# Opening of a graph-attention kernel: h normalised before the weights are waited for, key and query weights carried once, the first adjacency tile in two halves, constants and beta behind the first scores

## The chip, the cores and the metric

The kernel runs on all 8 cores of one Trainium2 chip, one graph of the batch on each core, with no traffic between cores. The metric is the device time of the slowest core in microseconds (us); lower is better. Cores 0 to 3 lie on one die and 4 to 7 on the other.

## The reference

x is 8 x 1024 x 64, adj is 8 x 1024 x 1024 with entries of 0 or 1 (about 1 in 128 set). For each graph:

```
h = maximum(layernorm(x), 0)
q, k, v = h @ Wq + bq, h @ Wk + bk, h @ Wv + bv        # 8 heads of 64
scores = q @ k.T / 8 + edge_bias[adj]
scores = leaky_relu(scores, 0.2), and -1e9 where adj == 0
out = x + (softmax(scores) @ v, heads side by side) @ Wp + bp
```

Only neighbours count, so the kernel gathers the few keys that a group of 16 queries can see instead of computing 1024 x 1024 scores.

## The kernel before

**Tiling.** The 1024 rows are 8 tiles of 128. A tile has 8 groups of 16 queries (GPT) and 4 pairs of groups (PPT), so there are 32 pairs (PAIRS). For each tile, `count`, `rank`, `mark` and the two `gather` functions make a one-hot table of the neighbours from the adjacency tile, which has a half by query (index 0) and a half by key (index 1), and pick at most 32 keys of each 128 for each group.

**Folding.** Scores are h times a folded matrix per head. `fold_scores` multiplies query by key weights on TensorE; ScalarE's `high_weights` and VectorE's `low_weights` split the result in two float32r parts, and `fill_q` multiplies both with the transposed h (`h_stack`). `fold_bias` gives the bias of q, `fold_constants` the constant of a head, `fill_beta`, `pick_beta` and `sum_beta` a per-query term (beta), and `fold_output` the constant of the output and the column sums of h. `fold_values` and `value_weights` do the same for value and output weights.

**Order.** Each engine has its own program, written out by hand: an opening, and then `for s in range(FIRST, LAST): step(s)` with s from -3 to 41. Within a step each stage works on another pair; its lag is a constant (`Y` = 3, `TURN` = 4 and so on, `COUNT` and `RANK` for the next tile's table, `LOAD` for the issue of an adjacency tile). Engines wait for one another by semaphores alone. In step s, TensorE writes scores(s) and VectorE reads them in `take_scores` (L1482); two score banks alternate.

**Queues.** SyncE issues x in two halves, then the first part of the weights with Wq and Wk each stored twice side by side (516 KB, `wts_in`), the bias rows, the second part of the weights (386 KB, `values_in`) and x again for the residual. GpSimd issues the adjacency tiles with a cast from int32 to bf16 (adj_bf, 512 KB as written): tile 0 at once, tiles 1 and 2 about 4 us later, tile 3 in step -1.

**Around the change.** VectorE normalises x (L1650 to L1682); ahead of the reciprocal (L1668) it waits for the weights, to copy the bias columns `bq_two`. TensorE begins with 11 filler matmuls (L950), waits for the weights, folds the scores, counts tile 0 and only then transposes h. VectorE makes beta's first half just before step -3. These lines show VectorE's wait:

```
            dve.wait_ge(wts_in, 16)
            for a, rows in enumerate(both):
                nc.vector.tensor_copy(bq_two[rows, :, a], bq_col[rows, :]).then_inc(bq_ready, 1)
            nc.vector.tensor_tensor(both_halves[:, :], ident[:, D:P], ident[:, 0:D], ALU.add)
            dve.wait_ge(std_ready, 1)
            nc.vector.reciprocal(row_rstd, row_std).then_inc(rstd_ready, 1)
```

## Time and profile before

| what | value |
|---|---|
| median of 3 runs | 148.36 us (147.27 to 148.64) |
| profiled execution, its own time | 148.39 us |
| its span on the slowest core (core 6) | 146.6 us (cores: 143.0 to 146.6) |
| TensorE matmul busy | 125.8 us, 86% |
| VectorE busy | 116.4 us, 79% |
| ScalarE busy | 95.9 us, 65% |
| GpSimd busy | 86.8 us, 59% |

The span runs from the first to the last instruction of a core. The profiled execution's own time is 1.8 us longer than the span; what lies around the span is taken as unchanged. A busy share is an average over an opening that waits for transfers and a loop in which several engines are nearly full, so each is read by stretch.

### The profile page before, as it was taken

The numbers are of one execution on the slowest core, as the hardware profiler recorded it, in microseconds if no ns is written. First come the engines' busy times: TensorE is split into PE (matmuls) and PEld (weight loads), VectorE is DVE, ScalarE is ACT, GpSimd is POOL, SyncE is SP. The second block draws the span as 40 slices with busy tenths as digits, with TensorE's granted clock in tenths as the row PEclk, the third lists the DMA queues.
The fourth block names the chain that finished last, engine by engine and source line by source line (L and its number), as shares of the span: only waits on it lengthen the run. The fifth ranks groups of instructions, "written<-read, shape, count | busy, mean of one in ns | idle before, by whom it ended". The sixth has DMA issues, their size and how long they took to land.

```text
span 146.6 us, 4092 instructions; the slowest of 8 cores (143.0 to 146.6 us)
## 1 busy us (share of the span) xinstructions
PE 125.8 (86%) x1349; PEld 112.5 (77%) x1349; DVE 116.4 (79%) x476; ACT 95.9 (65%) x266; POOL 86.8 (59%) x157
## 2 busy tenths in 40 slices
PE   7606979995988698999978999999999999999950
PEld 2106859884967687999868989999999999999650
DVE  1706478996999999998999888899989798997510
ACT  3333368995898368978958298889929976425400
POOL 6910101397886989898988977687852734541000
PEclk9999999999999999999999999999999999999995
DMA  5799940035042007200520270000000000000001
GB/s 87 137 176 198 205 164 7 0 44 106 0 89 60 0 0 104 46 0 4 88 55 4 19 129 22 0 0 4 2 8 17 0 2 0 4 5 18 2 12 26
DMA packets 3086, 6.77 MB, mean 46 GB/s; under 512 B 1266, under 2 KB 1522, under 8 KB 3058
## 3 DMA queue, kind: packets, MB, share of 16 engines
q0 software_dynamic: 1152, 4.19, 17.1%
q1 hardware_dynamic: 1906, 2.24, 6.3%
q8 instruction: 13, 0.21, 0.6%
q14 instruction: 15, 0.12, 0.3%
HBM read 9.84 MB, written 0.79 MB: 72 GB/s over the span
## 4 chain that ended last, share of the span: by engine, by line
PE 44%; DVE 25%; DMA 11%; issue 7%; POOL 5%; ACT 3%; SPq 1%; DVEq 0%; POOLq 0%
PE bank L1137 12%; DMA wts<-weights 7%; DVE w L1482 6%; PE bank L1120 6%; DMA adj_bf<-adj_both 4%; DVE onehot L1446 4%; PE bank L1156 4%; DVE w L1511 4%; PE bank L1027 3%; PE bank L1058 2%; PE bank L1092 2%; PE bank L1144 2%; PE bank L1090 2%; PE bank L1093 2%; POOL a_line L880 2%
## 5 line engine op out<-in xcount | busy, mean ns | idle before, releaser
L880 POOL TENSOR_SCALAR a_line<-w,a_bias 128x256 f32<-128x256 f32 x64 | 35.6, 556 | 21.7 <-DVE a_bias L1615 16.7
L1137 PE MATMUL bank<-nat_sb,pt 128*128 128x65 f32 x256 | 34.0, 276 | 2.4 <-DVE o_norm L1504 2.3
L1511 DVE SCALAR_TENSOR_TENSOR w<-w,shift,a_line 128x256 f32<-128x256 f32 x64 | 34.1, 536 | 0.6 <-POOL a_line L880 0.6
L1137 PEld LDWEIGHTS bank<-nat_sb,pt 128*128 128x128 f32 x256 | 31.1, 192 | 2.9 <-issue 2.8
L1482 DVE TENSOR_SCALAR_CACHE_REDUCE w<-bank 128x256 f32<-128x256 f32 x64 | 24.3, 416 | 1.6 <-PE bank L1093 1.5
L1092 PE MATMUL bank<-t_sb,q_hi 128*128 128x256 f32 x64 | 23.2, 365 | 0.0
L1284 ACT ACTIVATE t_sb<-bank 128x512 fp32r<-128x512 f32 x32 | 19.2, 608 | 5.6 <-PE bank L1110 5.5
L1321 ACT ACTIVATE pt<-bank 128x512 f32<-128x512 f32 x32 | 19.1, 598 | 5.3 <-PE bank L1120 5.2
L903 POOL TENSOR_TENSOR q_lo<-q_full,q_hi 128x256 fp32r<-128x256 f32 x24 | 18.7, 781 | 2.0
L1120 PE MATMUL bank<-ident,w 128*128 128x128 f32 x128 | 19.6, 275 | 0.0
L1093 PE MATMUL bank<-t_sb,q_lo 128*128 128x256 f32 x64 | 17.8, 279 | 0.0
L1090 PE MATMUL bank<-mask_own,sel 128*128 128x256 bf16 x64 | 17.8, 277 | 0.0
L1446 DVE TENSOR_TENSOR onehot<-val,ranks_to 128x512 f16<-128x512 f16 x32 | 16.9, 535 | 0.1
L1314 ACT ACTIVATE q_full<-bank,q_bias_lo 128x256 f32<-128x256 f32 x24 | 10.1, 476 | 9.4 <-PE bank L1058 9.2
L1344 ACT ACTIVATE o_turned<-bank 128x128 f32<-128x128 f32 x32 | 9.0, 282 | 9.3 <-PE bank L1144 9.1
L1120 PEld LDWEIGHTS bank<-ident,w 128*128 128x128 f32 x128 | 14.4, 140 | 0.7
L901 POOL TENSOR_SCALAR q_hi<-q_full 128x256 fp32r<-128x256 f32 x24 | 11.1, 462 | 6.3 <-ACT q_full L1314 5.5
L888 POOL TENSOR_SCALAR t<-t_sb 128x512 f16<-128x512 f32 x16 | 10.5, 656 | 6.0 <-ACT t_sb L1284 4.7
L1336 ACT ACTIVATE adj_bf<-adj_bf 128x256 bf16<-128x256 bf16 x32 | 13.7, 429 | 0.0
L1092 PEld LDWEIGHTS bank<-t_sb,q_hi 128*128 128x128 f32 x64 | 12.5, 195 | 0.3
L1027 PE MATMUL bank<-onehot,h_nl 128*128 128x256 f16 x64 | 12.3, 281 | 0.3 <-ACT t_sb L1284 0.3
L1328 ACT ACTIVATE nat_sb<-bank 128x256 f32<-128x256 f32 x32 | 12.5, 389 | 0.0
(138 smaller groups left out, 263.0 us busy)
## 6 DMA issues: line engine op xcount, KB each, us to landing
adj_bf<-adj_both POOLq DMA_DIRECT2D x8, 512.0 KB, 6.9
wts<-weights SPq DMA_DIRECT2D x1, 516.0 KB, 10.4
stack_store<-h_stack SPq DMA_DIRECT2D x1, 512.0 KB, 2.6
wts<-weights SPq DMA_DIRECT2D x1, 386.0 KB, 13.8
...
rows_sb<-bias_rows SPq DMA_DIRECT2D x1, 0.4 KB
```

The source lines that it names most:

```text
L880: nc.gpsimd.tensor_scalar(a_line[:, i % 4, :], w[:, i, :], 5.0, a_bias[:, i:i + 1], ALU.mult, ALU.add)\
L903: nc.gpsimd.tensor_tensor(lo, full, hi.bitcast(F32), ALU.subtract).then_inc(q_lo_ready, 1)
L1090: pe.matmul(dst, sel[:, g, :], mask_own[:, t % 2, 1 - g % 2], start=True, stop=False)
L1092: pe.matmul(dst, q_hi[:, y % 2, GPT * (t % 2) + g, :], keys, start=False, stop=False)
L1093: last = pe.matmul(dst, q_lo[:, y % 2, GPT * (t % 2) + g, :], keys, start=False, stop=True)
L1120: last = pe.transpose(turned_bank[:, P * (2 * u + k):P * (2 * u + k) + P], w[:, slot(p, u), P * k:P * k + P], ident[:, :])
L1137: last = pe.matmul(sums_bank(p)[:, u, :], pt[:, p % 2, u, k, :], nat_sb[:, p // PPT % 2, group(p, u), k, :], start=(k == 0), stop=(k == 1))
L1284: nc.scalar.activation(t_sb[:, t % 2].rearrange("p g t j -> p t g j")[:, 2 * f:2 * f + 2], keys_bank(t, f)[:, :].rearrange("p (t j g) -> p ...
L1321: nc.scalar.activation(pt[:, p % 2], turned_bank[:, :].rearrange("p (u k r) -> p u k r", u=2, k=2), ACT.Exp, scale=0.8).then_inc(probs_rea ...
L1446: nc.vector.tensor_tensor(onehot[:, t % 2, 2 * f:2 * f + 2], val[:, t % 2, 2 * f:2 * f + 2].unsqueeze(2).to_broadcast([P, 2, CAP, GPT]), r ...
L1482: nc.vector.tensor_scalar(w[:, i, :], row_banks[p % 2][:, SLOTS * u:SLOTS * u + SLOTS], 0.25, LEAST, ALU.mult, ALU.max, accum_out=wmax[:, ...
L1511: nc.vector.scalar_tensor_tensor(w[:, i, :], w[:, i, :], shift[:, i:i + 1], a_line[:, i % 4, :], ALU.add, ALU.max).then_inc(y_ready, 1)
```

## The change

The packed weights hold Wq and Wk once, so that the first transfer has 520 columns instead of 1032. VectorE doubles Wq on the chip (`wq_twice`), GpSimd doubles Wk (`wk_twice`). VectorE normalises x and makes the low half of h before it waits for the weights. TensorE has 25 filler matmuls, transposes h first, then counts, folds and fills; three further fillers stand between. Adjacency tile 0 comes as two transfers, by query (`adj_in[0]`) and by key (`by_key_in`). The second part of the weights waits on SyncE for all of these, tile 1 on GpSimd for the first weights, tile 2 for tile 0's second half; tile 3 and later ones are issued two steps earlier (`LOAD`). The residual x and the store of `h_stack` wait for scores. `fold_output` and `fill_beta(1)` move into step 2, beta's first half into step 0, value folding and what follows it one step later. SyncE reads the flag of the other program before it waits for the last outputs.

```diff
@@ -33,12 +33,12 @@
 SLOTS = TILES * CAP
 RING = 8
 HP = H // 2
-WARM_UP = 11
+WARM_UP = 25
...
-WQ, WK = 0, HP * P
-BQ = WK + HP * (P + 1)
+WQ, WK = 0, HP * D
+BQ = WK + HP * (D + 1)
@@ -82,6 +82,8 @@
...
         wts = sb("wts", [P, W_COLS], F32, fast)
+        wq_twice = sb("wq_twice", [P, HP, P], F32, fast)
+        wk_twice = sb("wk_twice", [P, HP, P], F32, fast)
@@ -750,10 +752,10 @@
...
-        LOAD = -13
-        COUNT, RANK, CHECK, ONEHOT, MASK, KEYS = -10, -8, -3, -7, -3, -4
+        LOAD = -15
+        COUNT, RANK, CHECK, ONEHOT, MASK, KEYS = -10, -8, -1, -7, -3, -4
...
-        FLAGS = PPT * TILES - 2
+        FLAGS = PPT * TILES - 1
@@ -811,8 +813,11 @@
                 sp.dma_start(x_rows[:, tiles, :], x_by_tile[:, tiles]).then_inc(x_in[part], 16)
             sp.dma_start(wts[:, 0:WV], weights[:, 0:WV]).then_inc(wts_in, 16)
             sp.dma_start(rows_sb[:, :], bias_rows).then_inc(rows_in, 16)
+
+            sp.wait_ge(wts_in, 16)
+            sp.wait_ge(adj_in[0], 16)
+            sp.wait_ge(by_key_in, 16)
             sp.dma_start(wts[:, WV:W_COLS], weights[:, WV:W_COLS]).then_inc(values_in, 16)
-            sp.dma_start(x_res[:, :, :, :], x_by_half).then_inc(x_res_in, 16)
@@ -824,14 +829,18 @@
...
                 step(s)
-                if s == FIRST:
+                if s == 0:
+                    sp.wait_ge(scores_ready, 1)
+                    sp.dma_start(x_res[:, :, :, :], x_by_half).then_inc(x_res_in, 16)
+                if s == 2:
                     sp.wait_ge(stack_copied, 2)
+                    sp.wait_ge(scores_ready, 4)
                     sp.dma_start(stack_store, h_stack[:, :].bitcast(F32)).then_inc(stack_stored, 16)
             sp.wait_ge(stack_stored, 16)
-            sp.wait_ge(out_done, 16 * 2 * BLOCKS)
             sp.wait_ge(kinds_known, 1)
             with sp.If(sp.value_load(other_kinds[0:1, 0:1]) > 0):
                 dense_sync(sp)
+            sp.wait_ge(out_done, 16 * 2 * BLOCKS)
@@ -842,7 +851,8 @@
...
-            load_adj(0)
+            pool.dma_start(adj_bf[:, 0, 0], adj_both[0][:, 0]).then_inc(adj_in[0], 16)
+            pool.dma_start(adj_bf[:, 0, 1], adj_both[0][:, 1]).then_inc(by_key_in, 16)
@@ -862,11 +872,17 @@
...
             nc.gpsimd.memset(w_halves[:, :, :, :], 0.0).then_inc(halves_zero, 1)
-            for t in range(1, 3):
-                load_adj(t)
...
+
+            pool.wait_ge(wts_in, 16)
+            nc.gpsimd.tensor_scalar(wk_twice[:, :, :].rearrange("p c (z d) -> p c z d", z=2),
+                                    wk_bias[:, :, 0:D].unsqueeze(2).to_broadcast([P, HP, 2, D]), 1.0, 0.0, ALU.mult, ALU.add)\
+                .then_inc(wk_doubled, 1)
+            load_adj(1)
+            pool.wait_ge(by_key_in, 16)
+            load_adj(2)
             pool.wait_ge(halves_zero, 1)
             pool.wait_ge(values_in, 16)
@@ -944,10 +960,10 @@
...
-            def keep_warm(count):
+            def keep_warm(count, bank=misc):
 
                 for _ in range(count):
-                    pe.matmul(misc[:, :], warm[:, :], warm[:, :].unsqueeze(1).to_broadcast([P, 4, P]), start=True, stop=True)
+                    pe.matmul(bank[:, :], warm[:, :], warm[:, :].unsqueeze(1).to_broadcast([P, 4, P]), start=True, stop=True)
@@ -960,6 +976,7 @@
             def fold_bias():
 
                 pe.wait_ge(bq_ready, 2)
+                pe.wait_ge(wk_doubled, 1)
@@ -987,8 +1004,7 @@
             def fold_output():
 
                 pe.wait_ge(bias_products, 3)
-
-                pe.wait_ge(q_split, 6)
+                use("turn", mean_ready, 1)
@@ -1030,6 +1046,8 @@
...
             def gather_masks(t):
                 pe.wait_ge(onehot_ready, 4 * t + 4)
+                if t == 0:
+                    pe.wait_ge(by_key_in, 16)
@@ -1044,7 +1062,7 @@
...
                 if y == 0 and c == 0:
                     pe.wait_ge(stack_copied, 2)
-                    pe.wait_ge(folded, 3)
+                    pe.wait_ge(folded, 2)
@@ -1098,11 +1116,7 @@
...
                         pe.wait_ge(t_16_copied[i], 2 * (p // PPT) + 2)
-                if p == 0:
-
-                    pe.wait_ge(folded, 5)
-                    pe.wait_ge(mean_ready, 1)
-                else:
+                if p >= 1:
                     pe.wait_ge(nat_copied, p)
@@ -1176,8 +1190,6 @@
...
-                if s == -2:
-                    fold_output()
@@ -1187,7 +1199,9 @@
...
-                if s == 3:
+                if s == 2:
+                    fold_output()
+                if s == 4:
                     fold_values()
...
-                if s == -1:
+                if s == 2:
                     fill_beta(1)
-                if s == 5:
+                if s == 6:
@@ -1213,13 +1227,6 @@
...
             pe.wait_ge(warm_ready, 1)
             keep_warm(WARM_UP)
-            pe.wait_ge(wts_in, 16)
-            fold_scores()
-            pe.wait_ge(groups_ready, 1)
-            pe.wait_ge(consts_ready, 6)
-            count(0)
-            fold_bias()
-            rank(0)
 
             pe.wait_ge(ident_ready, 1)
             pe.wait_ge(h_lo, 2)
@@ -1227,22 +1234,30 @@
...
             last.then_inc(h_turned, 1)
-            gather_masks(0)
-            count(1)
+            pe.wait_ge(groups_ready, 1)
+            pe.wait_ge(consts_ready, 6)
+            count(0)
+            keep_warm(2, t_bank)
+            pe.wait_ge(wq_doubled, 1)
+            fold_scores()
+            rank(0)
+            fold_bias()
+            keep_warm(1, t_bank)
+            fill_q(0, 0)
             for f in range(2):
                 gather_keys(0, f)
-            for c in range(HP):
+            gather_masks(0)
+            fill_q(0, 1)
+            count(1)
+            for c in range(2, HP):
                 fill_q(0, c)
-                if c == 0:
-                    rank(1)
+            rank(1)
             fold_constants()
             for f in range(2, 4):
                 gather_keys(0, f)
             fill_beta(0)
             fill_q(1, 0)
             for s in range(FIRST, LAST):
-                if s == 0:
-                    pe.wait_ge(heads_ready, 1)
                 step(s)
@@ -1387,17 +1402,19 @@
...
-            high_weights(0)
-            high_weights(1)
             act.wait_ge(h_turned, 1)
             for j in range(2):
...
-            copy_masks(0)
+            high_weights(0)
+            high_weights(1)
+            act.wait_ge(folded, 3)
+            high_q(0)
             for f in range(2):
                 copy_keys(0, f)
-            for c in range(HP):
+            copy_masks(0)
+            for c in range(1, HP):
                 high_q(c)
             for f in range(2, 4):
                 copy_keys(0, f)
@@ -1620,21 +1637,27 @@
...
-                if s == -1:
+                if s == 2:
                     dve.wait_ge(col_sums, 1)
                     nc.vector.tensor_copy(out_const[:, :], out_const_bank).then_inc(folded, 1)
                     nc.vector.tensor_scalar(mean_rep[:, :], sums_of_h[:, 0:1].to_broadcast([P, P]), UNIT, None, ALU.mult)\
                         .then_inc(mean_ready, 1)
-                if s == 2:
+                if s == 0:
+                    dve.wait_ge(heads_begun, 3)
+                    nc.vector.tensor_reduce(head_rows[:, :], same_h[:, :], AX_X, ALU.add).then_inc(heads_ready, 1)
+                    dve.wait_ge(heads_ready, 1)
+                    pick_beta(0)
+                    sum_beta(0)
+                if s == 3:
                     pick_beta(1)
-                if s == 3:
+                if s == 4:
@@ -1659,11 +1682,8 @@
...
-            dve.wait_ge(bq_zero, 1)
-            dve.wait_ge(wts_in, 16)
-            for a, rows in enumerate(both):
-                nc.vector.tensor_copy(bq_two[rows, :, a], bq_col[rows, :]).then_inc(bq_ready, 1)
             nc.vector.tensor_tensor(both_halves[:, :], ident[:, D:P], ident[:, 0:D], ALU.add)
+            nc.vector.tensor_scalar(bqk[:, :], ident[:, 0:H], 0.0, None, ALU.mult).then_inc(heads_begun, 1)
             dve.wait_ge(std_ready, 1)
@@ -1672,42 +1692,42 @@
...
-            nc.vector.tensor_scalar(bqk[:, :], ident[:, 0:H], 0.0, None, ALU.mult).then_inc(heads_begun, 1)
+            for part, tiles in enumerate(halves):
+                dve.wait_ge(h_hi, part + 1)
+                nc.vector.scalar_tensor_tensor(h_nl[:, tiles, D:P], h_nl[:, tiles, 0:D], -1.0, x_rows[:, tiles, :], ALU.mult, ALU.add)\
+                    .then_inc(h_lo, 1)
+            dve.wait_ge(bq_zero, 1)
+            dve.wait_ge(wts_in, 16)
+            nc.vector.tensor_copy(wq_twice[:, :, :].rearrange("p c (z d) -> p c z d", z=2),
+                                  wq.unsqueeze(2).to_broadcast([P, HP, 2, D])).then_inc(wq_doubled, 1)
+            for a, rows in enumerate(both):
+                nc.vector.tensor_copy(bq_two[rows, :, a], bq_col[rows, :]).then_inc(bq_ready, 1)
             dve.wait_ge(heads_begun, 2)
             for a, rows in enumerate(both):
                 nc.vector.scalar_tensor_tensor(bqk[rows, :].rearrange("p (c a) -> p a c", a=2)[:, a], bq_col[rows, :], QSCALE,
                                                bk_col[rows, :], ALU.mult, ALU.mult).then_inc(bias_products, 1)
-            for part, tiles in enumerate(halves):
-                dve.wait_ge(h_hi, part + 1)
-                nc.vector.scalar_tensor_tensor(h_nl[:, tiles, D:P], h_nl[:, tiles, 0:D], -1.0, x_rows[:, tiles, :], ALU.mult, ALU.add)\
-                    .then_inc(h_lo, 1)
+            low_weights(0)
             dve.wait_ge(consts_ready, 6)
             count_used(0)
-            take_ranks(0)
-            for f in range(3):
-                mark(0, f)
+            low_weights(1)
 
             dve.wait_ge(fold_ready, 2)
             nc.vector.tensor_scalar(q_bias[:, :], bias_bank, QSCALE, None, ALU.mult)
             nc.vector.tensor_scalar(q_bias_lo[:, :], bias_bank, QSCALE * UNIT, None, ALU.mult).then_inc(folded, 1)
-            mark(0, 3)
-            for a in range(2):
-                low_weights(a)
+            take_ranks(0)
+            for f in range(4):
+                mark(0, f)
+            low_q(0)
+            low_q(1)
             count_used(1)
+            low_q(2)
             take_ranks(1)
             for f in range(2):
                 mark(1, f)
-            for c in range(HP):
-                low_q(c)
-                if c == 1:
-                    dve.wait_ge(fold_ready, 3)
-                    nc.vector.tensor_copy(head_const[:, :], const_bank).then_inc(folded, 1)
-                    nc.vector.tensor_tensor(same_h[:, :], same_h[:, :], const_bank, ALU.mult).then_inc(heads_begun, 1)
-            dve.wait_ge(heads_begun, 3)
-            nc.vector.tensor_reduce(head_rows[:, :], same_h[:, :], AX_X, ALU.add).then_inc(heads_ready, 1)
-            dve.wait_ge(heads_ready, 1)
-            pick_beta(0)
-            sum_beta(0)
+            dve.wait_ge(fold_ready, 3)
+            nc.vector.tensor_copy(head_const[:, :], const_bank).then_inc(folded, 1)
+            nc.vector.tensor_tensor(same_h[:, :], same_h[:, :], const_bank, ALU.mult).then_inc(heads_begun, 1)
+            low_q(3)
             for s in range(FIRST, LAST):
                 step(s)
             dve.wait_ge(kinds_known, 1)
@@ -1723,10 +1743,11 @@
     def column(a):
         return a.reshape(HP, P).T
 
-    twice = [np.concatenate([by_channel(a)] * 2, axis=2).reshape(P, HP * P) for a in (Wq, Wv)]
-    with_bias = np.concatenate([by_channel(Wk), by_channel(Wk), column(bk)[:, :, None]], axis=2).reshape(P, HP * (P + 1))
+    once = by_channel(Wq).reshape(P, HP * D)
+    twice = np.concatenate([by_channel(Wv)] * 2, axis=2).reshape(P, HP * P)
+    with_bias = np.concatenate([by_channel(Wk), column(bk)[:, :, None]], axis=2).reshape(P, HP * (D + 1))
     by_row = Wp.reshape(HP, P, D).transpose(1, 0, 2).reshape(P, HP * D)
-    return np.ascontiguousarray(np.concatenate([twice[0], with_bias, column(bq), twice[1], by_row, column(bv)], axis=1))
+    return np.ascontiguousarray(np.concatenate([once, with_bias, column(bq), twice, by_row, column(bv)], axis=1))
 
 
 def kernel(x, adj, L0_gnn_Wq, L0_gnn_bq, L0_gnn_Wk, L0_gnn_bk, L0_gnn_Wv, L0_gnn_bv, L0_gnn_edge_bias, L0_gnn_Wp, L0_gnn_bp):
```

TensorE's opening before. The names in brackets are the semaphores waited for; `wts_in` is the first part of the weights, `h_lo` the finished low half of h.

```order
L950 MATMUL bank<-warm 128x512 [waits warm_ready]
L950 MATMUL bank<-warm 128x512 x10
L956 MATMUL bank<-wts 128x65 [waits wts_in]
L956 MATMUL bank<-wts 128x65 x7
L1005 MATMUL bank<-groups,adj_bf 128x8 [waits adj_in0,consts_ready,groups_ready]
L1005 MATMUL bank<-groups,adj_bf 128x8 x7
L964 MATMUL bank<-bq_two,wts 128x2 [waits bq_ready]
L964 MATMUL bank<-bq_two,wts 128x2 x3
L1013 MATMUL bank<-used,lower 128x64 [waits cnt_noted,used_ready]
L1228 MATMUL bank<-ident,h_nl 128x128 [waits h_lo,ident_ready]
```

The same place in the changed kernel:

```order
L966 MATMUL bank<-warm 128x512 x24
L1235 MATMUL bank<-ident,h_nl 128x128 [waits h_lo,ident_ready]
L1235 MATMUL bank<-ident,h_nl 128x128 x7
L1021 MATMUL bank<-groups,adj_bf 128x8 [waits adj_in0,consts_ready,groups_ready]
L1021 MATMUL bank<-groups,adj_bf 128x8 x7
L966 MATMUL bank<-warm 128x512 x2
L972 MATMUL bank<-wts,wq_twice 128x65 [waits wq_doubled]
L972 MATMUL bank<-wts,wq_twice 128x65 x7
L1029 MATMUL bank<-used,lower 128x64 [waits cnt_noted,used_ready]
L981 MATMUL bank<-bq_two,wk_twice 128x2 [waits wk_doubled,bq_ready]
```

The transposes and the count have moved ahead of the fold, and the fold waits for VectorE's doubling.

TensorE in step 2 of the changed kernel, from the count of tile 3 to the scores of step 3 (`wp_bv`, `rows_sb` and `ones,h_nl` are `fold_output`; `u_rep` is `fill_beta(1)`):

```order
L1021 MATMUL bank<-groups,adj_bf 128x8 [waits val_ready,adj_in3]
L1021 MATMUL bank<-groups,adj_bf 128x8 x7
L1009 MATMUL bank<-wp_bv,ones 128x64 [waits cnt_noted,bias_products]
L1009 MATMUL bank<-wp_bv,ones 128x64 x3
L1010 MATMUL bank<-rows_sb,ones 128x64
L1013 MATMUL bank<-ones,h_nl 128x2 x8
L1076 MATMUL bank<-h_stack,g_hi 128x256 [waits mask_copied]
L1089 MATMUL bank<-h_stack,u_rep 128x512 [waits beta_picked]
L1108 MATMUL bank<-mask_own,sel 128x256 [waits scores_taken]
```

VectorE in step 2 and the beginning of step 3:

```order
L1443 TENSOR_SCALAR used<-bank 128x64 [waits rank_done,cnt_done]
L1445 ISA cnt_unused,cnt_sums<-bank,zeros 128x64
L1445 ISA cnt_sums 128x1
L1642 COPY out_const<-bank 128x64 [waits col_sums]
L1643 TENSOR_SCALAR mean_rep<-bank 128x128
L1528 SCALAR_TENSOR_TENSOR w<-w,shift,a_line 128x256 [waits a_ready] x2
L1499 TENSOR_SCALAR w,wmax<-bank 128x256 [waits scores_ready]
```

`fold_output` stood in step -2 before; now it waits for VectorE's count, and VectorE then waits for its column sums.

## Rows read from the trace of the kernel before

**Rows 1.** Cores: span and granted clock, cores 1, 5 and 6

```profile
core 1: 143.0 us, clock 0.944
...
core 5: 146.5 us, clock 0.936
core 6: 146.6 us, clock 0.989
```

**Rows 2.** Busy time by stretch, core 6: us, then PE, PEld, DVE, ACT, POOL

```profile
37.70:50.00 12.30, 10.22 (x130) 9.20 (x128) 12.07 (x46) 8.77 (x25) 10.04 (x17) 1.00 0.24 45
```

**Rows 3.** Chain of waits, core 6: start us, us, what

```profile
1.73 10.43 DMA wts<-weights
...
29.11 6.19 DMA adj_bf<-adj_both
```

**Rows 4.** Instructions on tile wts, core 6: ns min/median/max, first to last start

```profile
L956 PE MATMUL bank<-wts x16: 414/414/473, 12.2 to 14.7; 64*128 64x65 f32 x16
...
L983 PE MATMUL bank<-wts x16: 272/272/321, 37.3 to 38.6; 64*128 64x64 f32 x16
...
L964 PE MATMUL bank<-bq_two,wts x8: 352/352/352, 15.3 to 16.8; 128*128 128x2 f32 x8
```

**Rows 5.** Timeline, core 6: start us, us, engine, line, operation [idle before]

```profile
1.07 4.87 PE L950 MATMUL bank<-warm 128*128 128x512 f16 x11 [1.07 <-DVE warm L1642]
...
8.44 0.20 ACT L1386 ACTIVATE flag_parts<-zeros 128x1 f32<-128x1 f32 x1
...
13.48 0.75 ACT L1389 ACTIVATE h_nl<-x_rows 128x256 f16<-128x256 f32 x2 [4.83 <-DVE x_rows L1672]
...
14.21 0.60 ACT L1257 ACTIVATE g_hi<-bank 128x512 fp32r<-128x512 f32 x1
...
14.28 0.76 DVE L1682 SCALAR_TENSOR_TENSOR h_nl<-h_nl,x_rows 128x256 f16<-128x256 f16 x2
...
16.99 1.04 PE L1228 MATMUL bank<-ident,h_nl 128*128 128x128 f16 x8
...
18.61 0.16 DVE L1691 TENSOR_SCALAR q_bias<-bank 128x8 f32<-128x8 f32 x1
...
19.09 0.74 DVE L1417 SCALAR_TENSOR_TENSOR g_lo<-bank,g_hi 128x256 fp32r<-128x256 f32 x2
...
26.29 1.00 PE L993 MATMUL bank<-wp_bv,ones 128*128 128x64 f32 x8
...
26.74 0.15 DVE L1707 TENSOR_REDUCE head_rows<-same_h 128x1 f32<-128x8 f32 x1
...
27.59 0.35 PE L997 MATMUL bank<-ones,h_nl 128*128 128x2 f16 x8
...
27.71 0.69 DVE L1472 TENSOR_REDUCE beta<-beta_pick 128x32 f32<-128x512 f32 x1
...
29.37 0.21 DVE L1625 COPY out_const<-bank 128x64 f32<-128x64 f32 x1
...
29.70 0.41 DVE L1482 TENSOR_SCALAR_CACHE_REDUCE w<-bank 128x256 f32<-128x256 f32 x1
...
35.74 0.23 DVE L1426 TENSOR_SCALAR used<-bank 128x64 bf16<-128x64 f32 x1 [1.30 <-PE bank L1005]
```

**Rows 6.** The same, core 1

```profile
1.07 4.00 PE L950 MATMUL bank<-warm 128*128 128x512 f16 x11 [1.07 <-DVE warm L1642]
...
8.27 2.88 PE L956 MATMUL bank<-wts 64*128 64x65 f32 x16 [3.20 <-DMA wts<-weights]
...
12.32 0.35 PE L1005 MATMUL bank<-groups,adj_bf 128*128 128x8 bf16 x8 [1.17 <-DMA adj_bf<-adj_both]
...
27.07 0.41 DVE L1482 TENSOR_SCALAR_CACHE_REDUCE w<-bank 128x256 f32<-128x256 f32 x1
```

**Rows 7.** The same, core 5

```profile
27.81 0.41 DVE L1482 TENSOR_SCALAR_CACHE_REDUCE w<-bank 128x256 f32<-128x256 f32 x1
```

**Rows 8.** What SP waited for, core 6: us in total, times, longest us

```profile
SPq L832 <- DMA out<-out_sb: 2.9, 1, 2.9
```

26 lines of the change are left out of this document (13 added, 13 removed).

## The prediction

> **What bounds the kernel now.** I read the cores first [rows 1]: the time is the slowest core's, 146.6 us of span on core 6, and core 5 is as slow although core 1 needs 3.6 us less. Then the chain of waits [rows 3]: on core 6 it begins with 10.43 us of the first weights, and later holds 6.19 us of adjacency tile 3. The timelines of the opening show how unequal cores are: core 6 can fold at 12.2 us [rows 4], core 1 at 8.27, but core 1 then waits for tile 0 until 12.32 [rows 6]. The first scores are read at 29.70 us on core 6, 27.07 on core 1, 27.81 on core 5 [rows 5 to 7]. From there to the end of the span they need 116.9, 115.9 and 118.7 us. So a gain in the opening must reach every core, and the loop is another matter: between 37.7 and 50 us VectorE is busy 12.07 of 12.30 us [rows 2]. Whatever the change puts on VectorE after the first scores costs its full length.
>
> **The change on core 6, step by step.** *Normalising.* ScalarE is free at 8.64 us (L1386), the high half takes 0.75, the low half's second piece half of 0.76: h_lo is complete at 9.8 instead of 15.0 [rows 5]. *The clock.* Eleven fillers took 4.87 us on core 6 and 4.00 on core 1 [rows 5, 6]: 0.44 each at 1.2 GHz, and on core 1 the last ones near half of that. With 25 I expect the rise to 2.4 GHz after about ten, and an end at about 1 + 4.9 + 14 x 0.22 = 9.0, before h_lo; with no rise it would be 12.1. *Transposes* took 1.04 at the lower level [rows 5]; half: 10.35. *The first count* costs 0.35 [rows 6] less overlap, two fillers 0.43: 11.0. *Weights.* The transfer is half as long; in proportion to 10.43 us it lands at 6.9, and unshortened at 12.2. I take the former, since less is queued beside it; VectorE's doubling (0.4 to 0.7 us, between L1482 with 256 elements and L1472 with 512 [rows 5]) then ends by 10.5 and hides behind count and fillers. GpSimd's doubling of Wk is needed only 4 us later: nothing. If the weights came at 12.2, 1.6 us would be lost. *Fold.* 16 records from 12.2 to 15.1 at the lower level, 37.3 to 38.9 at the higher [rows 4]: 1.6, so 12.6. High weights 0.60 of the first half have run by then, low weights 0.74 + about 0.2 [rows 5], the count's copies 0.4: 13.9. Rank 0.2 and the bias fold, 1.85 at the lower level [rows 4], 0.9 at the higher: 15.0, and q_bias at 15.3 instead of 18.61 [rows 5]. That is 3.3 us earlier.
>
> *From q_bias to the first scores read* it is 11.1 us now (18.61 to 29.70). Out of this stretch go the low weights (2 x 0.85), head_rows to beta (26.74 to 28.40, 1.66) and L1625 with its neighbour (0.33) [rows 5]: 7.4 at the least. At the most it stays 11.1, if other waits take their place: three of the four high_q now stand behind all four marks, the mask gather and its copy. ScalarE, VectorE and TensorE hand over to one another there, so I take 9.5, nearer the middle. The first scores are then read at 24.8, 4.9 us earlier on core 6. The same time holds on cores 1 and 5, where the transfers were earlier but the same work stood behind them: 2.3 and 3.0 us.
>
> *What the loop pays.* In step 0 VectorE gets head_rows, pick_beta and sum_beta: 1.66 us. In step 2 TensorE must wait for VectorE's count before fold_output, which runs from 26.29 to 27.94 us now, 1.65; VectorE waits for its end with nothing else to do, then does 0.33 more, and scores(3) stand behind fill_q and fill_beta(1), about 0.5 more. Sum 4.1 us, nothing at the least (if later stages are not late by it). Behind VectorE in that wait are bend(0), take_scores(3) and so a_line on GpSimd; TensorE has the scores of step 3 behind fold_output. *What the loop gets.* Tile 3, issued at 29.11 and landing at 35.3 [rows 3], is issued two steps earlier, behind tiles 1 and 2: on core 6 VectorE's 1.30 us of waiting for it (L1426 [rows 5]) goes; next late there is fold_output. On GpSimd the issues of tiles 1 and 2 now stand behind the first weights and tile 0; count(1) is needed near 19 us, and an issue at 9 us with 6.19 us to landing meets that. wp_bv waits for the second weights and has tile 3's issue behind it; needed at 28 us. SyncE's later residual load (needed in step 10) and h_stack store are hidden by the loop, and would cost nothing without that cover, for nothing waits but the end.
>
> *The end.* SyncE waits 2.9 us for the last outputs [rows 8], and only then reads the flag; the read now lies inside. The span ends 0.95 us after that wait (141.68 + 1.07 issue + 2.9 = 145.65): 0 to 0.95, I take 0.7 since part of that is the program's exit.
>
> *Sum.* Core 6: -4.9 + 4.1 - 1.3 - 0.7 = -2.8, 143.8 us. Core 1: -2.3 + 4.1 - 0.7 = +1.1, 144.1. Core 5, if it had core 6's wait: -3.0 + 4.1 - 1.3 - 0.7 = -0.9, 145.6; I cannot tell how much of its long loop is chance. The slowest core ends between 144.1 and 145.6; I take 144.6. With 1.8 us around the span that is **146.4 us** against 148.39 for this execution, which is the median of 148.36 within 0.03.
>
> Halving tile 0: nothing in these rows shows a half tile. Bounds for its first half: the weights' own landing on core 1 (8.27), and the whole tile's 12.32 [rows 6]. I take under 10.4, as its half of the bytes starts alone. The Trainium skill, "DMA: Bandwidth & Descriptors", section "Measured (HBM→SBUF, 128 partitions, SWDGE, issued from GpSimd)", states that transfers should be batched to at least 1 MiB to reach 75% of peak; by that, two halves finish later than one whole, and the rule speaks against this edit. No run here shows a half tile. By the rule the sum would be that of the third rival, 148.4 us or more; by the rows' bounds it stays 146.4.
>
> **Rivals.**
> *The opening gains less (0.25).* The stretch from q_bias stays at 11.1 us: 1.6 us less gained on every core, and 148.0 us. For it: each engine's program there changes order, and the waits removed may only move. Against: 3.7 us of work leaves it.
> *TensorE is at 1.2 GHz in the opening (0.12), slower.* Core 1 ended its fillers partly at the higher level, and after 3.20 us of idleness the fold ran at 414 ns a record, the lower level's figure [rows 4, 6]. The new opening has gaps of 1 to 1.5 us behind fold_scores and while marks run. If the clock is low from the transposes on: +0.5, +1.3, +0.9, and about 0.5 for the fillers between: 3.2 us, 149.6 us; with no rise at all another 2.3, 151.9. It decides once more than 2.0 us is lost. The Trainium skill, "TensorE: Matmul & The Clock Gate", section "What's actually happening", says that the throttled state is the default and activity releases it; the fillers of core 1 agree.
> *Half a tile is late (0.05), slower.* count(0) stands ahead of fold_scores on TensorE, and so holds everything behind it. If it waits until 12.32, 2.0 us are lost and the change is worth nothing; at 15.1, where core 6 counts now, 4.7 us and 151.1. Against: half the bytes, and the second weights no longer compete.
> *The loop hides its payment (0.16).* If VectorE's 4.1 us are taken up by later waits (TensorE is the fuller engine at the end), the slow cores keep 4.9 + 0.7, core 5 3.7: 142.8 + 1.8 = 144.6 or less; I take 143.6 us, with half of tile 3's wait besides. Against: VectorE is 98% busy in [rows 2].
>
> **Numbers.** Forecast 0.42, with a range of its own of 145.2 to 147.6; rivals as given. The range for 8 in 10 reaches from 143.6, the last rival, to 149.6, the clock's first case. Within 1% (1.5 us) counts as the same, about what a measurement can tell. Faster than 146.9: 0.35 of the forecast and 0.16, 0.51. Slower than 149.8: most of the half tile, some of the clock, 0.13. Same: 0.36.
>
> **What would show each step.** h_stack's copies near 10.5 to 11.5 us; fold_scores records at 272 ns, near 11 us; L1499's first row at 24.8 on all cores, within 1 us of one another; a wait of about 1.6 us on VectorE ahead of L1642; no wait for an adjacency tile on TensorE. The prediction is wrong if fold_scores or count(0) waits for a transfer, if the records of the opening are at 414 ns, if first scores come after 26 us, or if VectorE waits elsewhere in steps 0 to 3.

## The result: slower, and where on the core of the prediction

The changed kernel takes 155.36 us (median of 4 runs, 154.47 to 155.74) against 148.5 for the kernel before beside it: 1.0492 of it, 95% interval 1.0417 to 1.0566. Forecast were 146.4 us and a range up to 149.6. The profiled execution of the change took 154.47 us. The kernel times are medians of all executions, while a ratio and its interval compare only executions in the faster of the two states that these executions fall into, which are two of the four here and two of the four of e3.

The cores of the change (span and mean granted TensorE clock), against [rows 1]:

```profile
core 0: 151.9 us, clock 0.921
...
core 6: 151.7 us, clock 0.918
core 7: 152.8 us, clock 0.907
```

The busy tenths and the granted clock of its slowest core, in 40 slices of 3.8 us:

```profile
PE   7957996978949998699999899999999999999970
...
DVE  1773648593393596999999989999998798999630
...
PEclk9995568796595699999999999999999999999998
```

Read the three rows together. In slices 10, 11, 13 and 14 PEclk shows 6, 5, 5, 6; there PE stands at 8 or 9 and DVE at 3, 3, 3, 5. The clock is at or near its lower level, TensorE is nearly full, and VectorE has little to do. Slices 4 to 6, in the opening, show a clock of 5, 5, 6 with PE at 7, 9, 9.

Four marks divide core 6: the first scores read (first row of take_scores), the 17th row of bend, the last row of bend, the end of the span. Before: 29.70, 63.43, 134.60, 146.6 us. After: 28.27, 70.70, 140.46, 151.7 us.

| stretch, core 6 | before | after | difference | forecast |
|---|---|---|---|---|
| to the first scores | 29.70 | 28.27 | -1.4 | -4.9 |
| to the 17th bend (steps 0 to 11) | 33.73 | 42.43 | +8.7 | +4.1 - 1.3 |
| to the last bend | 71.17 | 69.76 | -1.4 | 0 |
| to the end | 12.0 | 11.24 | -0.8 | -0.7 |
| sum | 146.6 | 151.7 | +5.1 | -2.8 |

The opening of core 6 after (start us, us, engine, line, operation [idle before <- releaser]), against [rows 5]:

```profile
1.07 6.98 PE L966 MATMUL bank<-warm 128*128 128x512 f16 x25 [1.07 <-DVE warm L1665]
...
7.19 0.62 POOL L880 TENSOR_SCALAR wk_twice<-wts 128x512 f32<-128x512 f32 x1
8.88 0.76 DVE L1697 SCALAR_TENSOR_TENSOR h_nl<-h_nl,x_rows 128x256 f16<-128x256 f16 x2
...
9.78 0.61 PE L1235 MATMUL bank<-ident,h_nl 128*128 128x128 f16 x8 [1.73 <-DVE h_nl L1697]
...
10.23 0.34 PE L1021 MATMUL bank<-groups,adj_bf 128*128 128x8 bf16 x8
...
10.96 1.60 PE L972 MATMUL bank<-wts,wq_twice 64*128 64x65 f32 x16
...
14.27 1.84 PE L981 MATMUL bank<-bq_two,wk_twice 128*128 128x2 f32 x8
...
16.14 0.17 DVE L1715 TENSOR_SCALAR q_bias<-bank 128x8 f32<-128x8 f32 x1 [1.35 <-PE bank L981]
```

Up to fold_scores all of it stands within 1 us of the forecast: the fillers end at 8.05, the weights are there by 7.19, h_lo is done at 9.6, tile 0's half by 10.23, and fold_scores runs from 10.96 for 1.60 us. Then fold_bias takes 1.84 us instead of 0.9: TensorE was idle for 1.58 us behind fold_scores, and the granted clock of 14 to 16 us is 0.55.

The loop of core 6 after, TensorE's two new waits and VectorE's (same columns):

```profile
34.05 1.35 PE L1009 MATMUL bank<-wp_bv,ones 128*128 128x64 f32 x8 [1.52 <-DVE cnt_sums L1445]
...
36.36 0.23 DVE L1642 COPY out_const<-bank 128x64 f32<-128x64 f32 x1 [2.46 <-PE bank L1013]
...
40.03 0.42 DVE L1499 TENSOR_SCALAR_CACHE_REDUCE w<-bank 128x256 f32<-128x256 f32 x1 [2.34 <-PE bank L1111]
...
44.55 2.50 PE L1000 MATMUL bank<-wts 64*128 64x64 f32 x16 [2.14 <-DVE val_max L1453]
```

And the same core by stretch (us, then busy time and instructions of PE, PEld, DVE, ACT, POOL, then granted clock, DMA share, GB/s), against [rows 2]:

```profile
32.00:36.00 4.00, 2.43 (x24) 2.13 (x25) 1.83 (x12) 1.15 (x4) 3.07 (x7) 0.84 0.75 101
36.00:40.00 4.00, 4.00 (x27) 3.17 (x27) 1.34 (x4) 2.35 (x6) 2.07 (x4) 0.50 0.18 36
40.00:44.00 4.00, 2.41 (x21) 2.06 (x19) 3.90 (x16) 2.14 (x6) 2.04 (x3) 0.81 0.33 133
44.00:48.00 4.00, 3.46 (x21) 3.27 (x21) 2.27 (x6) 0.00 (x0) 2.33 (x5) 0.62 0.00 0
48.00:52.00 4.00, 4.00 (x52) 3.39 (x52) 1.94 (x9) 3.67 (x10) 1.93 (x4) 0.53 0.25 16
```

Behind each wait comes a stretch of 4 us with TensorE busy all the time at 0.50 to 0.53 and VectorE busy for 1.34 and 1.94 us. In [rows 2] VectorE was busy for 12.07 of 12.30. VectorE's waits for the scores' bank add up:

```profile
DVE w L1499 <- PE bank L1111: 9.5, 9, 3.7
```

Before they were 1.5 us in total (5 waits, the longest 0.5).

### The profile page after: what moved, and what is told of

The parts are those of the page before. It is cut to its first block, busy times and chain, and to the rows that moved or that the text cites. A ratio compares the mean times of both kernels' runs of the same rounds, so it can differ in the third digit from the quotient of the medians.

```text
span 152.8 us, 4134 instructions; the slowest of 8 cores (149.1 to 152.8 us)
## 1 busy us (share of the span) xinstructions
PE 135.2 (88%) x1366; PEld 119.2 (78%) x1366; DVE 115.3 (75%) x477; ACT 95.9 (63%) x266; POOL 88.6 (58%) x159
## 4 chain that ended last, share of the span: by engine, by line
PE 57%; DVE 22%; issue 8%; POOL 5%; ACT 3%; DMA 2%; DVEq 0%; SPq 0%; POOLq 0%
PE bank L1151 12%; PE bank L1134 6%; DVE w L1499 5%; PE bank L1076 4%; PE bank L1043 4%; PE bank L1170 4%; DVE onehot L1463 4%; PE bank L1108 4%; PE bank L1110 4%; PE bank L1111 4%; DMA x_rows<-x_by_tile 2%; PE bank L1158 2%; POOL a_line L896 2%; PE bank L1057 2%; DVE w L1528 2%
## 5 line engine op out<-in xcount | busy, mean ns | idle before, releaser
L1528 DVE SCALAR_TENSOR_TENSOR w<-w,shift,a_line 128x256 f32<-128x256 f32 x64 | 34.7, 546 | 0.4 <-POOL a_line L896 0.3
L1110 PE MATMUL bank<-t_sb,q_hi 128*128 128x256 f32 x64 | 24.6, 385 | 0.0
L1108 PE MATMUL bank<-mask_own,sel 128*128 128x256 bf16 x64 | 18.9, 295 | 0.0
L917 POOL TENSOR_SCALAR q_hi<-q_full 128x256 fp32r<-128x256 f32 x24 | 11.8, 490 | 12.0 <-ACT q_full L1329 9.7
L1111 PE MATMUL bank<-t_sb,q_lo 128*128 128x256 f32 x64 | 18.7, 292 | 0.0
L1463 DVE TENSOR_TENSOR onehot<-val,ranks_to 128x512 f16<-128x512 f16 x32 | 16.0, 511 | 0.1
L1110 PEld LDWEIGHTS bank<-t_sb,q_hi 128*128 128x128 f32 x64 | 13.6, 213 | 0.5
L1043 PE MATMUL bank<-onehot,h_nl 128*128 128x256 f16 x64 | 13.5, 302 | 0.1
L1111 PEld LDWEIGHTS bank<-t_sb,q_lo 128*128 128x128 f32 x64 | 13.1, 205 | 0.0
```

Source lines behind the costliest of these rows:

```text
L1043: last = pe.matmul(keys_bank(t, f)[:, 256 * i:256 * i + 256], h_nl[:, 2 * f + i, :], onehot[:, t % 2, 2 * f + i].rearrange("p j g -> p (j ...
L1108: pe.matmul(dst, sel[:, g, :], mask_own[:, t % 2, 1 - g % 2], start=True, stop=False)
L1110: pe.matmul(dst, q_hi[:, y % 2, GPT * (t % 2) + g, :], keys, start=False, stop=False)
L1111: last = pe.matmul(dst, q_lo[:, y % 2, GPT * (t % 2) + g, :], keys, start=False, stop=True)
L1463: nc.vector.tensor_tensor(onehot[:, t % 2, 2 * f:2 * f + 2], val[:, t % 2, 2 * f:2 * f + 2].unsqueeze(2).to_broadcast([P, 2, CAP, GPT]), r ...
L1528: nc.vector.scalar_tensor_tensor(w[:, i, :], w[:, i, :], shift[:, i:i + 1], a_line[:, i % 4, :], ALU.add, ALU.max).then_inc(y_ready, 1)
```

## The experiments

Theory A: TensorE's new waits let its clock fall to 1.2 GHz, and the time goes while it works at that level with VectorE behind it. Theory B: the moved lengths and waits cost what they are long, the clock nothing of its own. Theory C: the new opening is to blame. All ratios are to the kernel before on the same chip. "First", "to 17th" and "to last" are the three stretches of the table above, each as the median over the eight cores of the profiled execution. "Held" stands for fillers that are to hold the clock.

| kernel | ratio (95%) | first | to 17th | to last |
|---|---|---|---|---|
| before | 1 | 27.5 | 33.8 | 71.1 |
| the change | 1.0492 (1.0417 to 1.0566) | 27.9 | 42.4 | 69.8 |
| e1 new opening, old loop | 1.0087 (1.0040 to 1.0134) | 30.2 | 32.5 | 70.1 |
| e2 fold_values back | 1.0445 (1.0399 to 1.0491) | 27.8 | 41.4 | 69.8 |
| e3 change, fillers in 2 and 4 | 1.0203 (1.0144 to 1.0262) | 27.6 | 37.9 | 69.8 |
| e4 old opening, new loop | 1.0576 (1.0540 to 1.0612) | 25.3 | 42.5 | 71.1 |
| e5 as e1, opening held | 0.9857 (0.9814 to 0.9900) | 27.9 | 32.9 | 69.9 |
| e6 fold_output and betas back | 1.0549 (1.0451 to 1.0647) | 30.5 | 39.1 | 69.8 |
| e7 as e1, fold_output in step 1 | 0.9970 (0.9901 to 1.0039) | 29.1 | 33.1 | 70.2 |
| e8 as e7, opening held | 0.9877 (0.9825 to 0.9929) | 26.9 | 33.1 | 70.2 |
| e9 before, opening held | 145.4 to 150.3 us | 26.0 | 35.0 | 71.0 |
| e10 as e9, fold_output in step 1 | 146.3 to 152.2 us | 26.0 | 33.5 | 71.0 |
| e11 as e8, other order | 0.9850 (0.9790 to 0.9911) | 26.6 | 33.6 | 69.9 |
| e12 the change, all held | 1.0074 (1.0030 to 1.0117) | 25.9 | 38.1 | 69.8 |

**e1, the opening alone.** The loop as before:

```
-                if s == 2:
-                    fold_output()
-                if s == 4:
+                if s == -2:          (ahead of count, in turn_banks[1] again)
+                    fold_output()
+                if s == 3:
                     fold_values()
```
with fill_beta(1) in -1, pick_beta(1) in 2, sum_beta(1) in 3, the first beta ahead of the loop.

> The new opening with the loop of the kernel before: fold_output in step -2, fill_beta(1) in step -1, the first beta ahead of the loop, fold_values in step 3. Before stands at 148.5 us, the change at 155.4. Theory A (clock): TensorE's new waits in steps 2 and 4 are followed by a granted clock of 0.5 in steps 3 to 11, and that is where the time goes. Without them the granted clock is near 1.0 in the loop, steps 3 to 11 take what they took before, and the opening's gain of 0 to 2.5 us per core stays less the fold_output put back ahead of the first scores: 146 to 149 us. Theory B (lengths alone): the loop pays the lengths that were moved into it, 4.1 us, and the clock does no harm of its own: 151 us. Theory C (the opening): the new opening leaves TensorE, or the transfers, in a worse condition, and the loop's own edits matter little: 154 to 156 us, with the clock low in the loop still.

148.34 us, 1.0087. The stretch to the 17th bend is back at 32.5 us from 42.4, so C falls as the main cause, and the 9.9 us are more than the 4.1 us that B has. But there is no gain from the opening either. Core 6 of this run:

```profile
16.00:20.00 4.00, 4.00 (x54) 3.09 (x53) 2.61 (x10) 2.46 (x6) 0.59 (x2) 0.50 0.67 129
20.00:24.00 4.00, 2.58 (x19) 2.23 (x18) 3.19 (x14) 2.28 (x7) 1.20 (x3) 0.93 0.68 118
24.00:28.00 4.00, 4.00 (x26) 3.67 (x25) 2.18 (x5) 3.33 (x8) 1.31 (x3) 0.59 0.10 19
```

The lower level comes twice before the first scores. Two cores have no second fall (1.00 at 24 to 28 us): core 7, with the shortest span of the eight, 142.2 us, and core 1, where the first fall is longer (0.50 from 12 to 20 us) and the span is 144.7.

**e2 and e6, one half of the loop's edits each.** e2: `fold_values` in step 3, its followers a step earlier. e6: `fold_output`, both fills and picks as in e1, `fold_values` in step 4.

> The change with fold_values and its followers one step earlier, in step 3 as before; all else as changed. Theory A (clock): TensorE's wait of 2.46 us ahead of fold_values goes (in the kernel before it had none in step 3), so one of two falls of the clock goes, the one at 44 to 51 us; the wait in step 2 stays with its fall at 33 to 40 us: 151 to 153.5 us. Theory B (lengths): the wait of 2.46 us itself goes and nothing else: 153 us. A and B differ here in the granted clock of 44 to 51 us, 0.9 or more by A, still 0.5 by B. Theory C (opening): 155 us.

> The change with fold_output, the fills and picks of both betas where the kernel before has them, and only fold_values with its followers one step later, in step 4. It is the other half of the run in which fold_values alone went back (1.0445 of before; there fold_values in step 3 waited 2.19 us for pick_beta(1), so that its wait was not gone as expected). Theory A (clock): one wait of about 2.4 us ahead of fold_values, behind take_ranks of the same step, and behind it a granted clock of 0.5 for some 6 us: 1.02 to 1.035 of before (150 to 152 us). Theory B (lengths): only the wait counts, and VectorE works through it: 1.01 to 1.02, granted clock 1.0.

e2 took 153.39 us (1.0445), as both theories said. But what it was to take away was not taken away: fold_values in step 3 waited 2.19 us for pick_beta(1), which the change has put in that very step, and the granted clock was 0.50 to 0.93 at 36 to 48 us on the eight cores, low as in the change. It separates nothing. e6 says more, and it is worse than either theory said, 155.4 us (1.0549). Its core 6:

```profile
42.61 0.07 DVE L1456 DVE_READ_ACCUMULATOR2_ANT val_max<- 128x1 f32 x1
...
42.78 2.85 PE L1000 MATMUL bank<-wts 64*128 64x64 f32 x16 [3.68 <-issue]
...
48.58 0.42 DVE L1502 TENSOR_SCALAR_CACHE_REDUCE w<-bank 128x256 f32<-128x256 f32 x1 [4.63 <-PE bank L1111]
```
```profile
40.00:44.00 4.00, 1.22 (x8) 1.25 (x9) 3.95 (x12) 0.53 (x2) 3.55 (x6) 0.65 0.01 2
44.00:48.00 4.00, 4.00 (x23) 3.57 (x22) 0.00 (x0) 1.18 (x5) 1.31 (x4) 0.50 0.00 0
48.00:52.00 4.00, 4.00 (x55) 3.59 (x54) 2.54 (x10) 3.39 (x10) 2.63 (x5) 0.57 0.47 75
```

One placement, a step later: 3.7 to 3.9 us of idle TensorE on all eight cores (VectorE works through them, 3.95 of 4.00 us), then 4 us in which VectorE has nothing to do at all. From e1 to e6 the stretch to the 17th bend grows by 6.7 us. "<-issue" hides the cause of the wait: fold_values takes the turn bank over from rank(3) of the same step and so waits for take_ranks(3), whose last row (val_max, 42.61) ends just ahead of it; the change's row names it. How much of the 6.7 us is the clock and how much the wait, no run separates, for e6 was not run with fillers.

**e3, the waits kept and the clock held.** The decisive one:

```
                 if s == 2:
+                    pe.wait_ge(beta_picked, 1)
+                    keep_warm(6, turn_banks[0])
                     fold_output()
                 if s == 4:
+                    pe.wait_ge(beta_picked, 2)
+                    keep_warm(10, turn_banks[0])
                     fold_values()
```

> The change with TensorE kept busy in its two new waits: 6 fillers of 512 columns (0.22 us each at 2.4 GHz, 0.43 at 1.2) ahead of fold_output in step 2 and 10 ahead of fold_values in step 4, in a bank that is free there. The waits stay as long. Theory A (clock): the granted clock stays near 1.0 behind them, fold_output's rows return to 1.0 us and fold_values' sixteen to 1.6, TensorE no longer holds VectorE in steps 3 to 11: 148.5 to 152 us. Theory B (lengths): nothing is gained, up to 2 us are lost where the fillers are longer than the wait: 155 to 157.5 us. Theory C (opening): 155 to 157.5 us, the clock low whatever the fillers do.

151.1 us, 1.0203 where B has 155 or more. Only fillers and the waits ahead of them were added, and the kernel became 2.8% faster. Core 6 (its rows of the timeline, then the stretches):

```profile
31.89 1.46 PE L966 MATMUL bank<-warm 128*128 128x512 f16 x6
33.54 1.08 PE L1009 MATMUL bank<-wp_bv,ones 128*128 128x64 f32 x8 [0.19 <-DVE cnt_sums L1449]
...
39.60 2.33 PE L966 MATMUL bank<-warm 128*128 128x512 f16 x10 [0.17 <-DVE beta_pick L1487]
41.86 1.60 PE L1000 MATMUL bank<-wts 64*128 64x64 f32 x16
...
36.00:40.00 4.00, 3.46 (x33) 2.71 (x32) 3.45 (x13) 3.30 (x11) 2.56 (x5) 1.00 0.45 158
40.00:44.00 4.00, 4.00 (x30) 2.72 (x29) 3.53 (x11) 0.85 (x3) 3.51 (x6) 1.00 0.01 2
```

The granted clock is 1.00 from 32 to 52 us on all eight cores; fold_values' sixteen take 1.60 us instead of 2.50. The Trainium skill, "TensorE: Matmul & The Clock Gate", section "A second HAM failure mode: psum-queue depth-cycling", tells of a kernel whose short idle times between groups of matmuls made the clock oscillate and lowered its throughput; the trace of the change agrees, with 0.84, 0.50, 0.81, 0.62, 0.53 in five stretches.

**e4, the loop alone on the old opening.** The edits of the loop in the kernel before.

> The kernel before with the loop's edits alone: fold_output and fill_beta(1) in step 2, the first beta in step 0, fold_values and its followers one step later; opening, weights, halves and the numbers LOAD and CHECK as before. Theory A (clock): the same falls of the granted clock in steps 3 to 11 as in the change, 154 to 158 us (it has not the opening's gain, save for fold_output's 1.65 us and the beta's 1.66 that leave the stretch before the first scores). Theory B (lengths): as much as was moved out is paid in the loop, and the wait ahead of fold_output besides: 149.5 to 151.5 us, clock 1.0. Theory C (opening): 148 to 150 us.

155.3 us, 1.0576: the whole loss without a line of the new opening. B (at most 151.5) and C fall. It also shows something not expected: its first scores are read at 25.3 us, earlier than the change's 27.9. On core 0 they stand 9.0 us behind q_bias (15.15 to 24.11), with the same q_bias time on core 0 as the change has (15.15, then 26.81). On the median core this stretch is 11.1 us before, 9.0 in e4 and 11.9 in the change: what was moved out of the old opening is gained there, and the new opening gives it away again, 1.7 us of it by its clock (e12, with fillers, has 10.2).

**e5, e7, e8, the opening's clock and a place without a wait.** The fillers of e5 (on e1) and e8 (on e7):

```
-WARM_UP = 25
+WARM_UP = 31
...
             fold_scores()
+            keep_warm(4, t_bank)
             rank(0)
...
+            pe.wait_ge(folded, 3)
+            keep_warm(3, turn_banks[0])
             rank(1)
+            keep_warm(3, turn_banks[0])
             fold_constants()
```
e7 puts `fold_output` and VectorE's copies in step 1 on e1.

> The new opening with the loop of before (as in the run with the old loop, which took 1.0087 of before), and TensorE kept busy in the opening's four gaps: 31 fillers instead of 25 ahead of the transposes, 4 behind fold_scores, 3 ahead of rank(1), 3 ahead of fold_constants. Theory A (clock in the opening): the granted clock of 0.5 at 12 to 20 and 24 to 28 us, seen on most cores of the change and of that run, is what ate the opening's gain. Held at 1.0, fold_scores takes 1.6 us instead of up to 2.8, fold_bias 0.9 instead of 1.84, fill_q(0, .) and fold_output their shorter lengths: the first scores come 1.5 to 3 us earlier than there, and the time is 0.97 to 0.99 of before (143 to 146 us). Theory D (the order itself): the new opening is bound by the hand-overs between the engines and the clock is covered; the time stays at 1.00 to 1.01 of before, or rises where fillers are longer than their gap.

> The change with fold_output in step 1 instead of 2, and the rest of the loop (betas, fold_values in step 3) as in the kernel before. Step 1 has no count and no rank of its own, so fold_output need not wait for VectorE's work of the same step, and its 1.65 us still lie behind the first scores. Theory A (clock, and the place of the wait): TensorE waits under 0.5 us ahead of fold_output, no fall of the clock in steps 2 to 11, and as fold_output no longer stands ahead of the first scores these come 1 to 1.6 us earlier than with the old loop: 0.995 to 1.005 of before. If work moved behind the first scores costs its length wherever it stands: as the old loop, 1.005 to 1.015. If any fold_output inside the loop starts a fall: 1.03 or more.

> The run before this one (fold_output in step 1) with the fillers of the opening's four gaps. By theory A both gains add: 0.965 to 0.985 of before, 142 to 145 us, faster than either kernel. If the clock's share in the opening is covered by other engines: as the run before this one.

145.15 us (0.9857), 146.74 (0.9970) and 145.69 (0.9877). The fillers took 2.3% off the same program (1.0087 to 0.9857), though they held the clock only in part (0.62 to 0.84 at 16 to 20 us on five of e5's eight cores); the first scores went from 30.2 to 27.9 us, and the slowest core's span from 146.2 to 143.7. The page of e5's slowest core:

```profile
DVE  1573849779999999999999999999989798998610
...
PEclk9999969999999999999999999999999999999997
```

e7 confirms that fold_output in the loop does little harm where nothing makes it wait: 33.1 us to the 17th bend against 32.5 in e1, and 1.1 us earlier first scores. The two gains did not add as expected: e8 is not faster than e5, although its first scores come 1.0 us earlier; both intervals overlap nearly whole.

**e9 and e10, is it the order or the clock?** The kernel before with `WARM_UP` 31, 3 fillers behind fold_scores and 5 behind the transposes; e10 with fold_output in step 1 besides.

> The kernel before, its order and transfers untouched, with fillers alone: 31 instead of 11 ahead of the first weights, 3 behind fold_scores, 5 behind the transposes. Theory A (clock) in its strong form says that the gain of the held new opening (0.9857 of before) is the clock's and not the order's: here fold_scores takes 1.6 us instead of 2.88, fold_bias 0.9 instead of 1.85, the first scores come 1.5 to 2.5 us earlier: 0.983 to 0.993. The rival: the order (h first, weights once, half tiles) brings what was gained, and the old opening is bound by its transfers (weights at 8.3 to 12.2 us, tile 0 at 12.3): 0.995 to 1.005.

> The run before this one, with fold_output and its two copies on VectorE in step 1 (fold_values, betas and all else as before). In the run of the new opening with fold_output in step 1 no fall of the clock followed. If work taken from ahead of the first scores to a step without a wait is hidden in part: 0.3 to 1.5 us less than the run before this one. If it costs its length behind the first scores: the same as it.

Inconclusive in time. Four of the eight executions took 145.4 to 146.7 us, near e5, the others 150.0 to 152.2, each with one or two cores at 148.3 to 150.5 us of span and a mean clock of 0.926 to 0.955; no interval can be given. The trace is clearer: with fillers the old opening reads its first scores at 26.0 us, 1.5 us earlier than without and 1.9 earlier than the new opening with fillers and the same loop (e5, 27.9). e9 loses this again up to the 17th bend, 35.0 us against 32.9. On its cores 0, 4 and 6 TensorE waits 1.3 to 1.9 us for adjacency tile 3, and fold_values behind it takes 2.88 us instead of 1.60. Core 6 of e9:

```profile
28.00:32.00 4.00, 2.26 (x48) 1.69 (x48) 3.09 (x13) 3.29 (x10) 2.81 (x6) 1.00 0.78 137
32.00:36.00 4.00, 3.90 (x33) 3.57 (x34) 3.28 (x13) 2.91 (x9) 3.55 (x7) 0.65 0.00 0
36.00:40.00 4.00, 4.00 (x23) 3.62 (x22) 2.66 (x8) 0.66 (x2) 3.73 (x6) 0.50 0.15 12
```

On cores 2 and 5 the clock falls near 46 us, behind a wait of 2.2 us. These five cores need 34.9 to 35.6 us to the 17th bend, the other three 32.7 to 33.2. e10 has no such loss, and its median core reaches the last bend at 130.6 us, against 130.7 in e5, 131.9 in e9 and 133.4 in the kernel before. So by the trace the old order, with fillers and fold_output in step 1, gets as far as the new one. Whether the new opening gives steadier times is not settled by four executions.

**e11, another order behind q_bias.** count(1) ahead of fill_q(0, 1), rank(1) ahead of fill_q(0, 3), gather_keys(0, 2) and (0, 3) ahead of fold_constants, VectorE's low_q between its other work.

> The new opening, held, with fold_output in step 1 (0.9877 of before) and the stretch behind q_bias in another order: count(1) ahead of fill_q(0, 1), rank(1) ahead of fill_q(0, 3), gather_keys(0, 2) and (0, 3) ahead of fold_constants; VectorE takes count_used(1) and take_ranks(1) between the low_q. The stretch from q_bias to the first scores is 10.6 to 11.3 us in the held runs, 8.9 in the kernel before with the loop's edits alone; two waits stand in it, 1.5 us of VectorE for high_q(1) and 1.78 us of ScalarE for gather_keys(0, 2), which stands behind fold_constants. If the order behind q_bias is what ate the opening's gain, 1 to 2 us go: 0.974 to 0.983. If VectorE's work there sets the length: as the run with the old order, 0.985 to 0.99.

144.92 us, 0.985 (0.979 to 0.991): 0.3 us earlier first scores than e8 and no difference in time that could be told. My idea of which two waits ate the stretch was not worth its 1 to 2 us.

**e12, the change itself, held in all six places.**

> The change itself, nothing moved, with the fillers of all six places: the opening's four and those ahead of fold_output in step 2 and fold_values in step 4. If the clock is all that was missed beside the opening's order, the trace gives the sum: first scores near 26.8 us (as in the held runs), from there to the seventeenth bend 33.3 us as before and 4.1 to 4.6 for what the loop was given, 69.8 from there to the last bend, and 11.3 to the end of the span: 145.3 to 145.8 on the typical core, 147 to 149 us in time (0.995 to 1.01 of before). If the loop's edits cost more than their lengths by another way (VectorE, the later loads, the other order), it stays at 150 us or more (over 1.02), as with the fillers of steps 2 and 4 alone (1.0203).

148.67 us, 1.0074 (1.0030 to 1.0117), in the middle of the sum. VectorE still waits for fold_output (2.46 in the change, now 1.91), but the scores behind it come almost in time (2.34, now 0.47); core 6:

```profile
34.43 0.22 DVE L1650 COPY out_const<-bank 128x64 f32<-128x64 f32 x1 [1.91 <-PE bank L1013]
...
36.42 0.42 DVE L1507 TENSOR_SCALAR_CACHE_REDUCE w<-bank 128x256 f32<-128x256 f32 x1 [0.47 <-PE bank L1111]
...
44.24 0.42 DVE L1507 TENSOR_SCALAR_CACHE_REDUCE w<-bank 128x256 f32<-128x256 f32 x1 [1.58 <-PE bank L1111]
```

From 1.0492 to 1.0074 nothing but fillers and the waits ahead of them was added: 6.2 us of 148.5 are the clock's. That is the least, for on five of the eight cores it still fell to 0.50 to 0.70 at 16 to 20 us; from 24 to 52 us it is 1.00 on all eight. By the stretches 2.0 of them lie ahead of the first scores (27.9 to 25.9) and 4.3 in the loop (42.4 to 38.1). What then still separates the change from e8 in the loop, 38.1 against 33.1, are 5.0 us of moved work and waits, of which 1.0 comes back ahead of the first scores (26.9 to 25.9).

## Why the prediction was wrong, step by step

*Normalising, fillers, transposes, count, weights, halves.* Right. h_lo at 9.6 on core 6 (forecast 9.8), transposes done at 10.4 (10.35), fold_scores in 1.60 to 1.71 us on cores 0 to 6 (2.71 on core 7, where the clock fell in it). The weights were there by 7.2 (6.9, in proportion to their bytes). The half tile was in time: count(0) on core 6 had no wait, on core 1 one of 0.66 us; the Trainium skill's rule on batching, which the prediction cites ("DMA: Bandwidth & Descriptors", section "Measured (HBM→SBUF, 128 partitions, SWDGE, issued from GpSimd)"), cost nothing on the path, though a half took 8.2 us from issue to landing (the whole tiles behind them 5.8, both as medians):

```profile
adj_bf<-adj_both POOLq DMA_DIRECT2D x2, 256.0 KB, 8.2
```

*The clock.* This is the step that failed, twice: the prediction put what a fall of the clock costs behind TensorE's new pauses at nothing. In the opening I had it rise and stay; it was granted 0.50 to 0.58 at 16 to 20 us on all eight cores. That was my second rival, given 0.12 and priced at 3.2 us; it cost at least 2.0. For the loop I had no clock at all. [rows 4] had the signature (272 ns in step 3, 414 in the opening), and I used it only ahead of the first scores. I counted what VectorE waits for fold_output, 1.65 us, and let TensorE's own idle time ahead of it (1.52 us on core 6) cost nothing. Price of that omission: 4.3 us (42.4 against 38.1).

*q_bias to first scores, 9.5 us.* On core 6 it was 12.1 (16.14 to 28.27), beyond my upper bound of 11.1, the old stretch's length. Part of the old stretch ran at the lower level too (fill_q's rows take 0.41 us each up to 24.0 us, 0.28 behind); the new one has that level up to 21.0 us and a second time from 25.4 to 27.6 (0.41 again). With fillers (e12) it is 10.3 on core 6, and the first scores come at 25.9 on the median core, 1.1 later than my 24.8. So the moved work does leave the stretch, and the gain is half as large as I took it: 11.1 to 10.2 on the median core instead of 9.5. The old order, freed of the same work, needs 9.0 (e4).

*What the loop pays, 4.1 us.* With the clock held, 5.2: 38.1 in e12 against 32.9 in e5, which has the same opening, loads and fillers and the old loop. The missing part is fold_values, which I costed at nothing: it moved into the step whose rank shares its bank and waits for VectorE there, 2.14 us on core 6 of the change and 2.2 to 2.9 on the others. In e12 VectorE then waits 1.6 us for the scores behind it on all eight cores (the row at 44.24), a wait that e5 does not have. By itself this placement costs as much as the whole change (e6).

*What the loop gets, 1.3 us for tile 3.* The wait is gone: on no core does TensorE wait for a tile of adjacency in the loop. But the stretch to the 17th bend in e5, with the same earlier loads and the old loop, is only 0.9 us shorter than before on the median core. That the wait can cost more than its length shows in e9, whose clock fell behind it on three cores. Besides, 1.4 us came from a stretch in which I had forecast nothing, from the 17th bend to the last; e1, e5 and e12 have it too, e4, e9 and e10 do not, so it belongs to the new opening's side of the change (loads two steps earlier, the check two steps later, the later residual load). Which of them, no run told apart.

*The end, -0.7 us.* It was -0.76 (12.0 to 11.24 from the last bend). From the last output's issue, 1.07 us long, the span ends 4.16 us later, 4.92 before:

```profile
147.54 1.07 SPq L828 DMA_DIRECT2D out<-out_sb  x2
```

*The signs.* Those of the opening's first half came true. The first scores stand at 26.8 to 29.4 us, not within 1 us of one another, and the wait ahead of L1642 is 2.46 us, not 1.6. "First scores after 26 us" was named as what would make the prediction wrong. There was none for the granted clock behind the first scores, which would have said all.

**Faster than both:** e5, e8 and e11, at 144.9 to 145.7 us, 1.2 to 1.5% under the kernel before. All have the new opening with fillers, and fold_values in step 3. That the order of the opening is needed for it is not shown: e10's median core is as short (142.2 us of span against 142.4 in e5).
